# Moving the residual addition of the last stage from GpSimd to VectorE

## The chip, the cores and the metric

The kernel runs on one core of one Trainium2 chip. The metric is the device time of one execution in microseconds (us): the median of the runs of a kernel. Of each kernel one execution was also recorded by the profiler, instruction by instruction.

The engines of a core are named PE (TensorE; PEld is its weight loads), DVE (VectorE), ACT (ScalarE), POOL (GpSimd) and SP (SyncE, which here only issues DMA transfers). Each works through its own list of instructions in order, and they meet at semaphores.

## The reference, cut to what matters

The input `x` has 20000 rows of 512 floats. A graph network of two attention layers is added to it, and then a small feed-forward network (ffn) is applied to each row. The change lies in the last lines of the ffn and the addition behind it:

```python
h = jax.nn.relu(jnp.einsum('bsd,bfd->bsf', x, W1m) + b1m[:, None, :])
out = jnp.einsum('bsf,bdf->bsd', h, W2m) + b2m[:, None, :]
res = x + out
mu = res.mean(axis=-1, keepdims=True)
var = res.var(axis=-1, keepdims=True)
return (res - mu) * jax.lax.rsqrt(var + LN_EPS) * lng + lnb
...
x = x + _L0_ffn_ref(_layernorm(x, axis=-1)[None], ...)[0]
```

Here the hidden layer `h` is 32 wide, everything is float32, and the last line's addition of `x` to the scaled result is the operation that is moved.

## The kernel before, in words

The kernel is a row of stages, each a block in which every engine has its own list: `transform_first`, `edge_pass` (layer 0), `transform_second`, `edge_pass` (layer 1), `gate` and `merge` (which prepare the merged weights and write the two tables that the last stage reads), and `ffn`. The change touches `ffn` alone, which begins at about 2726 us of the profiled execution and runs to its end.

`ffn` goes through the 20000 rows in 157 tiles of 128 rows (the last has 32), and in 40 groups of four tiles where the first product is concerned. In the stage's arrays `GT` is 4 (tiles in a group), `FX` and `FY` are 8 (buffers of `x1`, the loaded rows, and of `y`, the results), `FO` is 5 (PSUM banks for the second product).

Each engine's list is written by `pipeline(n, steps)`: for k from below zero to n-1 it appends, in the order given, each step for tile k + ahead. So the list `[(scale, 2), (measure, 6), (invert, 4), (low_units, 10)]` makes DVE do, in iteration k, `scale` of tile k+2, `measure` of tile k+6, `invert` of tile k+4, and, in every fourth iteration, `low_units` of the group that begins with tile k+10. The order is fixed; an instruction whose semaphore is not there yet holds all behind it on the same engine.

The way of one tile:

- SP loads a group's transposed rows into `nT` (line 1394) and a tile's rows into `x1` (line 1400).
- PE: `first` multiplies a group (line 1486, 8 matmul records for a group); `second` multiplies a tile and adds the residual of the inner layer by a product with the identity (lines 1495 and 1497). The result is in one of the five `psO` banks, so `second` of tile t waits until `centre` has read tile t-5.
- ACT `units` (line 1462) and DVE `low_units` (lines 1427 and 1429, on 32 partitions, partitions 32 to 63) make the hidden layer.
- DVE `measure`: `bn_stats` from PSUM (line 1436) and `bn_aggr` (line 1439).
- ACT `root`: a square root of 128x1 (line 1468).
- DVE `invert`: reciprocal of 128x1 (line 1444), and a `scalar_tensor_tensor` of 128x1 (line 1446) that multiplies two columns of one small tile.
- ACT `centre` (line 1474): PSUM to `y`, 128x512.
- DVE `scale` (line 1451): `y` times `lng`, 128x512, both operands in SBUF.
- POOL `final` (line 1417): `y` plus `x1`, 128x512, both operands in SBUF. It is the only work of POOL in this stage.
- SP `store` (line 1405): waits for `final` of the tile and writes `y` to the output. SP's own order is load_T (17 tiles ahead), load (5 ahead), store (0); `load` of tile t waits for `final` of tile t-8, and `centre` of tile t waits for the store of tile t-8.

Of the kernel before, what the change touches and what calls it, by code (L numbers as in the profile page):

```python
# [10 lines left out]
ALU = mybir.AluOpType  # L11
# [30 lines left out]
FX = 8  # L42
FY = 8
# [3 lines left out]
def pipeline(n, steps):  # L47

    for k in range(-max(a for _, a in steps), n):
        for step, ahead in steps:  # L50
            if 0 <= k + ahead < n:
                step(k + ahead)


def need(eng, sem, value):

    if value > 0:
        eng.wait_ge(sem, value)
# [30 lines left out]
def group(nc, c, name, products, **rings):  # L89

    s = {p: c.enter_context(nc.semaphore(f"{name}_{p}")) for p in products.split()}
    for p, n in rings.items():
        s[p] = [c.enter_context(nc.semaphore(f"{name}_{p}{u}")) for u in range(n)]
    c.callback(lambda: clear(nc, [q for v in s.values() for q in (v if type(v) is list else [v])]))
    return s


def build(nc, x, xT, xT_rest, src, dst, w, out):
# [19 lines left out]
    with ctx:  # L118
# [35 lines left out]
        with ExitStack() as c:  # L154
            def sb(name, shape, dt=F32):
                return c.enter_context(nc.sbuf_tensor(name, shape, dt))

            g["ln_g"], g["ln_b"] = sb("ln_g", [P, D]), sb("ln_b", [P, D])
            g["w1m"], g["b1m"] = sb("w1m", [P, KC, 3, F]), sb("b1m", [3 * F, 1])
            g["w2parts"], g["hidden"] = sb("w2parts", [FS, D], F32R), sb("hidden", [FS, 2, GT * P], F32R)  # L160
            g["mean"] = sb("mean", [P, KC])
            with ExitStack() as c2:
                inputs = merge_inputs(nc, c2, w, g)
                gate(nc, g, inputs)
                merge(nc, g, inputs)
            ffn(nc, out, g)
# [1187 lines left out]
def ffn(nc, out, g):  # L1354
# [3 lines left out]
    n_tiles, n_full, n_rest = g["n_tiles"], g["n_full"], g["n_rest"]  # L1358
# [5 lines left out]
    def size(t):  # L1364
        return P if t < n_full else n_rest

    def width(q):
        return min(N - q * GT * P, GT * P)

    def group_at(t, step):  # L1370

        if t % GT == 0:
            step(t // GT)

    with ExitStack() as c:  # L1375
        def sb(name, shape):
            return c.enter_context(nc.sbuf_tensor("f_" + name, shape, F32))
# [3 lines left out]
        x1 = sb("x1", [P, FX, D])  # L1381
        y = sb("y", [P, FY, D])
        st6, mv = sb("st6", [P, 2, 6]), sb("mv", [P, MR, 2])
        s = group(nc, c, "f", "first units full hidden second stats aggregated scale inverted offset centred scaled final",
                  loaded=FX, loaded_T=5, stored=FY)
        block = c.enter_context(nc.Block())

        @block.sync
        def _(sp):
            def load_T(t):  # L1390
                def step(q):
                    n, u = width(q), q % 5
                    need(sp, s["second"], (q - 4) * GT)
                    sp.dma_start(nT[:, u, :, 0:n], nT_table[q, :, :, 0:n]).then_inc(s["loaded_T"][u], 16)
                group_at(t, step)

            def load(t):
                r, u = size(t), t % FX
                need(sp, s["final"], t - FX + 1)
                sp.dma_start(x1[0:r, u, :], x1_table[t * P:t * P + r, :]).then_inc(s["loaded"][u], 16)  # L1400

            def store(t):
                r, u = size(t), t % FY
                sp.wait_ge(s["final"], t + 1)
                sp.dma_start(out[t * P:t * P + r, :], y[0:r, u, :]).then_inc(s["stored"][u], 16)

            pipeline(n_tiles, [(load_T, 17), (load, 5), (store, 0)])
            for u in range(FY):
                sp.wait_ge(s["stored"][u], 16 * len(range(u, n_tiles, FY)))

        @block.gpsimd
        def _(pool):
            def final(t):
                r, u = size(t), t % FY
                pool.wait_ge(s["scaled"], t + 1)
                pool.wait_ge(s["loaded"][t % FX], 16 * (t // FX + 1))  # L1416
                pool.tensor_tensor(y[0:r, u, :], y[0:r, u, :], x1[0:r, t % FX, :], ALU.add).then_inc(s["final"], 1)  # L1417

            pipeline(n_tiles, [(final, 0)])

        @block.vector
        def _(dve):
            def low_units(t):
                def step(q):
                    n, b, low = width(q), q % 2, slice(F, 2 * F)
                    dve.wait_ge(s["units"], q + 1)
                    dve.tensor_scalar(full[low, b, 0:n], psH[b][low, 0:n], b1m[low, 0:1], 0.0, ALU.add, ALU.max).then_inc(s["full"], 1)  # L1427
                    dve.wait_ge(s["full"], q + 1)
                    dve.tensor_tensor(hidden[low, b, 0:n], full[low, b, 0:n], hidden[low, b, 0:n].bitcast(F32),  # L1429
                                      ALU.subtract).then_inc(s["hidden"], 1)  # L1430
                group_at(t, step)

            def measure(t):
                r, b = size(t), t % 2
                dve.wait_ge(s["second"], t + 1)
                dve.bn_stats(st6[0:r, b, :], psO[t % FO][0:r, :]).then_inc(s["stats"], 1)  # L1436
                dve.wait_ge(s["stats"], t + 1)
                need(dve, s["centred"], t - MR + 1)
                dve.bn_aggr(mv[0:r, t % MR, :], st6[0:r, b, :]).then_inc(s["aggregated"], 1)  # L1439

            def invert(t):
                m = mv[0:size(t), t % MR, :]
                dve.wait_ge(s["scale"], t + 1)
                dve.reciprocal(m[:, 1:2], m[:, 1:2]).then_inc(s["inverted"], 1)  # L1444
                dve.wait_ge(s["inverted"], t + 1)
                dve.scalar_tensor_tensor(m[:, 0:1], m[:, 0:1], -1.0, m[:, 1:2], ALU.mult, ALU.mult).then_inc(s["offset"], 1)  # L1446

            def scale(t):
                r, u = size(t), t % FY
                dve.wait_ge(s["centred"], t + 1)  # L1450
                dve.tensor_tensor(y[0:r, u, :], y[0:r, u, :], lng[0:r, :], ALU.mult).then_inc(s["scaled"], 1)  # L1451

            pipeline(n_tiles, [(scale, 2), (measure, 6), (invert, 4), (low_units, 10)])

        @block.scalar
        def _(act):
# [82 lines left out]
```

## Time and profile before

| what | value |
|---|---|
| median of 3 runs | 3123.32 us (3123.16 to 3124.56) |
| the profiled execution, its own time | 3123.16 us |
| its span in the profile | 3121.4 us |
| busy over the whole span | PE 85%, DVE 84%, ACT 54%, POOL 45% |
| mean granted TensorE clock | 0.936 of full speed |
| first and last start of `final` | 2747.0 and 3115.1 us |

The profiled execution's own time is 1.8 us more than its span: the span runs from the first to the last recorded piece of work. A share of busy time over the whole span says little about the last stage, since the stages have different limits; the sections below read that stage alone. Short instructions of DVE begin before the one ahead of them has fully ended in the records, so that what an instruction costs its engine is best read as the distance from its start to the start of the next.

### The profile page before, as it was taken

How to read it: one execution, taken by the hardware profiler on the slowest of the kernel's cores; microseconds unless marked ns; L12 is line 12 of the kernel's file. 1: busy time of each engine (PE TensorE's matmuls, PEld its weight loads, DVE VectorE, ACT ScalarE, POOL GpSimd, SP SyncE). 2: the span in 40 equal slices, each digit the busy share in tenths (PEclk: the TensorE clock that was granted, in tenths of full speed). 3: DMA queues.
4: the chain of work that ended last, by engine and by line, in shares of the span. 5: the costliest groups of instructions: out<-in, count | busy, mean ns of one | idle time of the engine just before them, and what ended most of it. 6: DMA issues, size and time to landing. Idle time of an engine off the chain costs nothing. (4 is left out here: it accounts for less than half of the span.)

```text
span 3121.4 us, 41550 instructions
## 1 busy us (share of the span) xinstructions
PE 2649.8 (85%) x11205; PEld 1805.3 (58%) x11205; DVE 2609.8 (84%) x5677; ACT 1688.5 (54%) x4291; POOL 1396.3 (45%) x1218
## 2 busy tenths in 40 slices
PE   7999998987787099999979788851999999698886
PEld 5777776433333078888854333320788888566664
DVE  7989997799999367767649999994988888389998
ACT  3545554377667433333314767673778888344444
POOL 0012220788886133333328888852333333045555
PEclk8999999999999599999989999975999999799998
DMA  8989997688887488888857888865999999289997
GB/s 321 343 303 321 318 336 286 204 224 222 226 219 187 130 269 275 270 265 266 264 197 197 222 224 221 224 164 203 379 356 349 350 343 318 88 304 334 334 334 256
DMA packets 355219, 830.72 MB, mean 266 GB/s; under 512 B 57630, under 2 KB 58176, under 8 KB 344778
## 3 DMA queue, kind: packets, MB, share of 16 engines
q1 hardware_dynamic: 265464, 622.14, 57.1%
q0 software_dynamic: 87072, 202.14, 25.6%
q10 hardware_dynamic: 2452, 3.79, 0.4%
q8 instruction: 93, 1.52, 0.2%
q14 instruction: 138, 1.13, 0.1%
HBM read 510.62 MB, written 329.28 MB: 269 GB/s over the span
## 5 line engine op out<-in xcount | busy, mean ns | idle before, releaser
L890 PE MATMUL bank<-wr,nT_e 128*128 128x512 f32 x1280 | 614.6, 625 | 25.3 <-DVE z_e L749 24.9
L1047 PE MATMUL bank<-whi,t_hi 128*128 128x512 f32 x1256 | 524.1, 417 | 24.1 <-DVE t_lo L408 24.1
L1048 PE MATMUL bank<-wlo,t_hi 128*128 128x512 f32 x1256 | 499.3, 398 | 0.0
L1049 PE MATMUL bank<-whi,t_lo 128*128 128x512 f32 x1256 | 498.0, 396 | 0.0
L890 PEld LDWEIGHTS bank<-wr,nT_e 128*128 128x128 f32 x1280 | 244.1, 201 | 286.2 <-issue 285.1
L1417 POOL TENSOR_TENSOR f_y<-f_y,f_x 128x512 f32<-128x512 f32 (+1 forms) x157 | 198.8, 1266 | 276.0 <-DVE f_y L1451 276.0
L914 POOL DMA_INDIRECT vin<-touched,node_slot x157 | 170.2, 1084 | 337.6 <-DMA vin<-rows 334.8
L914 POOL DMA_INDIRECT g_vin<-touched,node_slot x157 | 174.2, 1110 | 326.0 <-DMA g_xin<-in_x 308.6
L693 ACT ACTIVATE w_e<-vs_e,ex_e 128x128 f32<-128x128 f32 x640 | 204.3, 390 | 167.1 <-DVE acc_e L817 115.6
L1047 PEld LDWEIGHTS bank<-whi,t_hi 128*128 128x128 f32 x1256 | 237.8, 189 | 75.6 <-issue 17.6
L1049 PEld LDWEIGHTS bank<-whi,t_lo 128*128 128x128 f32 x1256 | 237.1, 189 | 58.5
L986 ACT CAST t_hi<-bank 128x512 fp32r<-128x512 f32 (+1 forms) x157 | 91.9, 585 | 328.9 <-PE bank L1049 328.9
L646 POOL DMA_INDIRECT vs_e<-rows,src_row x160 | 243.9, 1524 | 48.8 <-issue 48.8
L1237 PE MATMUL bank<-g_hi,whi 128*128 128x512 f32 (+1 forms) x640 | 264.8, 414 | 0.0
L1048 PEld LDWEIGHTS bank<-wlo,t_hi 128*128 128x128 f32 x1256 | 238.3, 190 | 45.4
L1238 PE MATMUL bank<-g_hi,wlo 128*128 128x512 f32 (+1 forms) x640 | 251.5, 393 | 0.0
L657 POOL TENSOR_TENSOR z_e<-z_e,v_att 128x512 f32<-128x512 f32 x160 | 205.1, 1282 | 103.3 <-DVE z_e L754 102.7
L1239 PE MATMUL bank<-g_lo,whi 128*128 128x512 f32 (+1 forms) x640 | 251.2, 393 | 0.0
L644 POOL DMA_INDIRECT nv_e<-rows,dst_row x160 | 172.3, 1077 | 175.8 <-POOLq L82 130.1
L882 PE MATMUL bank<-ident,nv_e 128*128 128x128 f32 x640 | 110.9, 299 | 151.5 <-DMA vs_e<-rows,src_row 145.2
L1015 DVE TENSOR_TENSOR t_lo<-bank,t_hi 128x512 fp32r<-128x512 f32 (+1 forms) x157 | 108.2, 689 | 154.4 <-PE bank L1049 154.4
L298 POOL DMA_INDIRECT ordered<-pair,place x79 | 76.2, 964 | 354.5 <-DVE place L460 354.5
(245 smaller groups left out, 6284.1 us busy)
## 6 DMA issues: line engine op xcount, KB each, us to landing
rows<-t_row SPq DMA_DIRECT2D x312, 512.0 KB, 3.9
w_e<-w_e POOLq DMA_DIRECT2D x160, 256.0 KB, 3.9
touched<-done_e SPq DMA_DIRECT2D x160, 256.0 KB, 3.2
xin<-in_x SPq DMA_DIRECT2D x156, 256.0 KB, 4.6
xTin<-in_xT SPq DMA_DIRECT2D x156, 256.0 KB, 3.5
vin<-rows SPq DMA_DIRECT2D x156, 256.0 KB, 3.9
g_vin<-rows SPq DMA_DIRECT2D x156, 256.0 KB, 5.7
g_xin<-in_x SPq DMA_DIRECT2D x156, 256.0 KB, 6.4
```

The lines of the kernel that those rows point to most:

```text
L646: pool.indirect_dma_start(vs[:, u, :], None, halves, bass.IndirectOffsetOnAxis(g["src_row"][:, t:t + 1].bitcast(U32), 0)).then_inc(got[u], 16)
L657: pool.tensor_tensor(z[:, b, 1, :], z[:, b, 1, :], att[:, :], ALU.mult).then_inc(s["product_own"], 1)
L693: act.activation(w1[:, b, h * C:(h + 1) * C], vs[:, u, h * C:(h + 1) * C], ACT.Copy, scale=probs[:, 0, h, t % G:t % G + 1])
L890: pe.matmul(psR[b][:, :], nT[:, b, cc, :], wr[:, cc, :], start=(cc == 0), stop=False)
L914: pool.indirect_dma_start(to, None, g["touched"][layer][:, :], bass.IndirectOffsetOnAxis(g["node_slot"][0:r, t:t + 1].bitcast(U32), 0), bo ...
L1047: pe.matmul(ps, hi[:, cc, :], whi[:, cc, :], start=(cc == 0), stop=False)
L1048: pe.matmul(ps, hi[:, cc, :], wlo[:, cc, :], start=False, stop=False)
L1049: last = pe.matmul(ps, lo[:, cc, :], whi[:, cc, :], start=False, stop=(cc == KC - 1))
L1237: pe.matmul(psG[cc][:, 0:n], whi[:, k, cols], hi[:, b, k, 0:n], start=(k == 0), stop=False)
L1238: pe.matmul(psG[cc][:, 0:n], wlo[:, k, cols], hi[:, b, k, 0:n], start=False, stop=False)
L1239: last = pe.matmul(psG[cc][:, 0:n], whi[:, k, cols], lo[:, b, k, 0:n], start=False, stop=(k == KC - 1))
L1417: pool.tensor_tensor(y[0:r, u, :], y[0:r, u, :], x1[0:r, t % FX, :], ALU.add).then_inc(s["final"], 1)
```

## The change

`final` leaves POOL's list, which is then empty in this block, and becomes a step of DVE's list: the same instruction with the same two waits and the same semaphore, for tile k+2 in iteration k, behind `invert` and ahead of `low_units`. Nothing else is changed.

```diff
-        @block.gpsimd
-        def _(pool):
-            def final(t):
-                r, u = size(t), t % FY
-                pool.wait_ge(s["scaled"], t + 1)
-                pool.wait_ge(s["loaded"][t % FX], 16 * (t // FX + 1))
-                pool.tensor_tensor(y[0:r, u, :], y[0:r, u, :], x1[0:r, t % FX, :], ALU.add).then_inc(s["final"], 1)
-
-            pipeline(n_tiles, [(final, 0)])
-
...
-            pipeline(n_tiles, [(scale, 2), (measure, 6), (invert, 4), (low_units, 10)])
+            def final(t):
+                r, u = size(t), t % FY
+                dve.wait_ge(s["scaled"], t + 1)
+                dve.wait_ge(s["loaded"][t % FX], 16 * (t // FX + 1))
+                dve.tensor_tensor(y[0:r, u, :], y[0:r, u, :], x1[0:r, t % FX, :], ALU.add).then_inc(s["final"], 1)
+
+            pipeline(n_tiles, [(scale, 2), (measure, 6), (invert, 4), (final, 2), (low_units, 10)])
```

## Rows read from the trace of the kernel before

**Rows 1.** Windows: length, busy us (x instructions) of PE, PEld, DVE, ACT, POOL; PEclk, DMA share, GB/s.

```profile
2850.00:2950.00 100.00, 88.44 (x470) 61.79 (x469) 95.73 (x233) 47.58 (x97) 53.26 (x43) 1.00 0.98 334
2950.00:3050.00 100.00, 89.48 (x467) 61.34 (x465) 95.74 (x233) 46.16 (x95) 53.60 (x43) 1.00 0.98 334
```

**Rows 2.** Waits from 2720 us on: who waited for whom, us in total, times, longest.

```profile
POOL f_y L1417 <- DVE f_y L1451: 276.0, 157, 105.4
...
PE bank L1495 <- ACT f_y L1474: 41.0, 75, 1.6
...
DVE f_st L1436 <- PE bank L1497: 4.3, 2, 2.4
```

**Rows 3.** Groups by line, 2745 to 3117 us: busy us, mean ns, idle before.

```profile
L1417 POOL TENSOR_TENSOR f_y<-f_y,f_x 128x512 f32<-128x512 f32 (+1 forms) x157 | 198.8, 1266 | 276.0 <-DVE f_y L1451 276.0
...
L1446 DVE SCALAR_TENSOR_TENSOR f_mv<-f_mv 128x1 f32<-128x1 f32 (+1 forms) x157 | 67.5, 430 | 5.4
```

**Rows 4.** Timeline of one iteration without `low_units`: start us, length us, engine, line.

```profile
2802.70 0.68 DVE L1451 TENSOR_TENSOR f_y<-f_y,ln_g 128x512 f32<-128x512 f32 x1
...
2803.30 0.68 DVE L1436 BATCH_NORM_STATS2 f_st<-bank 128x6 f32<-128x512 f32 x1
2803.46 1.27 POOL L1417 TENSOR_TENSOR f_y<-f_y,f_x 128x512 f32<-128x512 f32 x1 [0.69 <-DVE f_y L1451]
...
2804.29 0.46 DVE L1446 SCALAR_TENSOR_TENSOR f_mv<-f_mv 128x1 f32<-128x1 f32 x1
2804.67 0.68 DVE L1451 TENSOR_TENSOR f_y<-f_y,ln_g 128x512 f32<-128x512 f32 x1
```

**Rows 5.** Timeline of DVE at the stage's start and around a `low_units`.

```profile
2746.12 0.16 DVE L1446 SCALAR_TENSOR_TENSOR f_mv<-f_mv 128x1 f32<-128x1 f32 x1
2746.20 0.68 DVE L1451 TENSOR_TENSOR f_y<-f_y,ln_g 128x512 f32<-128x512 f32 x1
...
2749.76 0.16 DVE L1446 SCALAR_TENSOR_TENSOR f_mv<-f_mv 128x1 f32<-128x1 f32 x1
2749.95 0.74 DVE L1427 TENSOR_SCALAR f_units_full<-bank,b1m 32x512 f32<-32x512 f32 x1
...
2751.44 0.69 DVE L1451 TENSOR_TENSOR f_y<-f_y,ln_g 128x512 f32<-128x512 f32 x1
2752.16 0.70 DVE L1436 BATCH_NORM_STATS2 f_st<-bank 128x6 f32<-128x512 f32 x1
```

**Rows 6.** Timeline in the `gate` stage, where POOL issues indirect transfers.

```profile
2445.11 0.66 DVE L1198 TENSOR_TENSOR g_shifted<-g_x,ln_b 128x512 f32<-128x512 f32 x1
...
2445.68 0.68 DVE L1178 TENSOR_TENSOR g_x<-g_xin,g_vin 128x512 f32<-128x512 f32 x1
...
2446.12 1.11 POOL L914 DMA_INDIRECT g_vin<-touched,node_slot  x1 [5.07 <-DMA g_xin<-in_x]
...
2446.28 0.69 DVE L1204 TENSOR_TENSOR g_lo<-bank,g_hi 128x512 fp32r<-128x512 f32 x1
...
2447.07 0.16 DVE L1193 SCALAR_TENSOR_TENSOR g_mv<-g_mv 128x1 f32<-128x1 f32 x1
```

**Rows 7.** Timeline of the end, from 3111 us.

```profile
3111.26 1.26 POOL L1417 TENSOR_TENSOR f_y<-f_y,f_x 128x512 f32<-128x512 f32 x1 [0.70 <-DVE f_y L1451]
3111.28 1.25 DVE L1446 SCALAR_TENSOR_TENSOR f_mv<-f_mv 32x1 f32<-32x1 f32 x1
3112.45 0.67 DVE L1451 TENSOR_TENSOR f_y<-f_y,ln_g 128x512 f32<-128x512 f32 x1
...
3113.21 1.26 POOL L1417 TENSOR_TENSOR f_y<-f_y,f_x 128x512 f32<-128x512 f32 x1 [0.69 <-DVE f_y L1451]
3113.36 1.65 DVE L1451 TENSOR_TENSOR f_y<-f_y,ln_g 32x512 f32<-32x512 f32 x1 [0.24 <-ACT f_y L1474]
3115.09 1.25 POOL L1417 TENSOR_TENSOR f_y<-f_y,f_x 32x512 f32<-32x512 f32 x1 [0.62 <-DVE f_y L1451]
```

**Rows 8.** Windows of PE alone: length, busy us, PEclk, DMA share, GB/s.

```profile
3094.00:3096.00 2.00, 0.78 (x5) 0.98 0.41 143
3096.00:3098.00 2.00, 1.91 (x9) 0.50 0.76 255
```

**Rows 9.** Window in the edge pass of layer 0; columns as in Rows 1.

```profile
720.00:740.00 20.00, 14.87 (x43) 6.64 (x42) 19.79 (x30) 13.73 (x46) 16.50 (x14) 1.00 0.89 222
```

## The prediction

> **What bounds the kernel now.** I read the windows first. In two long stretches of the last stage DVE is busy 95.7 us of 100, PE 88 to 89, POOL 53 [rows 1]. A high share alone does not prove a bound, so the waits come next. Over the stage POOL waited 276.0 us for DVE's `scale`, PE waited 41.0 us in 75 places for `centre` of ACT (which itself follows DVE's `invert`), and DVE waited for PE twice, 4.3 us in total [rows 2]. So everybody waits for DVE and DVE for nobody. What is missing from 100 us of DVE are the few hundredths between an instruction and the next one that depends on it. The stage's pace is the length of DVE's list.
>
> Then the timeline of one iteration. From `scale` at 2802.70 to `scale` at 2804.67 it takes 1.97 us for a tile [rows 4]. Inside it, one instruction is odd: line 1446 works on 128x1 and lasts 0.46 us, and it ends at 2804.75. POOL's addition started at 2803.46 and lasted 1.27 us, to 2804.73. The same instruction at the start of the stage, when POOL was not adding, took 0.16 us, and the next one followed 0.08 us behind its start [rows 5]. At the end of the stage line 1446 starts 0.02 us behind POOL's start and lasts 1.25 us, as long as POOL's 1.26, and the last `scale`, on 32 partitions, starts 0.15 us behind POOL's start and lasts 1.65 us [rows 7]. `bn_stats` from PSUM, which also lies beside POOL's addition, takes 0.68 as usual [rows 4]. I read this as: a DVE instruction with two SBUF operands cannot start until POOL's addition ends. A control is the `gate` stage: line 1193 is the same operation, POOL's indirect transfer is under way (2446.12 to 2447.23), and it takes 0.16 us [rows 6]. So DVE already pays for POOL's addition, in line 1446: mean 430 ns over 157 tiles [rows 3].
>
> The SBUF page of the Trainium skill ("SBUF — State Buffer", section "SBUF: two separate sides") says that VectorE instructions with two SBUF inputs and GpSimd share a port pair that is locked for a whole instruction, and the loser blocks. The rows above agree by 1.25 against 0.16 us.
>
> **The change, part by part.** First, what it adds: 157 additions on DVE, 128x512, two SBUF operands. The nearest rows are `scale` itself, 0.68 us long, with the next instruction 0.60 us behind its start [rows 4], and the chain 1198, 1178, 1204 in `gate`, where 128x512 instructions follow each other at 0.57 and 0.60 us [rows 6]. These too carry waits for semaphores that are already there. I take 0.60: 157 x 0.60 = +94.2 us. Lower end 0.57: +89.5. Upper end 0.72, the distance behind a `scale` that stands next to a `low_units` [rows 5]: +113.0. `final` waits for `scaled` of its own tile, but `scale` stands at the head of the same iteration, with `measure` and `invert` between, more than a microsecond earlier, so that wait is free; and it waits for the load, which POOL never had to wait for.
>
> Second, what it takes away. POOL's 198.8 us of work [rows 3] lie beside DVE's and are worth nothing by themselves. But with POOL silent line 1446 falls from 430 to 160 ns: 67.5 - 157 x 0.16 = 42.4 us back. I see nothing else in the list that POOL holds up, except at the end.
>
> Third, `low_units`. Its instructions work on partitions 32 to 63, and around them the overlap of neighbours is gone: line 1446 to line 1427 is 0.19 instead of 0.08, and `scale` to `bn_stats` 0.72 instead of 0.60 [rows 5]. In every fourth iteration `final` now stands between 1446 and 1427. So 1446 gets its 0.08 back (-0.11) and `final` costs 0.72 (+0.12). That is 39 times 0.01 us, nothing.
>
> The Trainium skill ("VectorE: DVE Perf Modes", section "Two Vector instructions with no wait between them") has a model for it: an instruction whose operands start in another group of 32 partitions than the last ones did is held until all earlier ones have finished. By it only a quarter of the additions cost the full length, and the sum stays as it is.
>
> Fourth, the end. Before, the last free point is line 1446 at 3111.28; the last addition ends at 3115.09 + 1.25 = 3116.34, which is 5.06 us later [rows 7]. Afterwards, from the same point: 0.08 to `final`, 0.60 to `scale`, 0.72 to its dependent `final`, 0.60 to the last `scale`, 0.72 to the last `final`, 0.68 to its end, 3.40 us. That is 1.66 us less. The terms above have booked three additions (+1.80) and the return of line 1446 (1.25 - 0.16 = -1.09), +0.71, in that stretch. The correction is -1.66 - 0.71 = -2.4 us.
>
> Sum: 94.2 - 42.4 + 0 - 2.4 = +49.4 us. The profiled execution's own time is 3123.16 (span 3121.4), 0.16 under the median of the runs, which is no difference. Forecast 3172.6 us, 1.6% slower.
>
> What else moves: `final` of a tile ends 1.59 + 0.08 + 0.68 = 2.35 us behind the start of its `scale`, where POOL's ended 2.03 behind [rows 4]. Stores and loads on SP follow `final`, so they are 0.3 us late once, not per tile, while the tile's period grows from 2.36 to 2.67 us, and with it the room that eight buffers give. `centre` comes right behind `invert` as before. PE's slack only grows.
>
> **The rivals.**
> (a) *Line 1446 stays long.* If its 430 ns came from the wait on the reciprocal and not from POOL, nothing comes back: 3123.2 + 94.2 - 2.4 = 3215. The 0.16 with a silent POOL speaks against it. Chance 0.04.
> (b) *No overlap for the additions.* At 0.72 each, in the three of four iterations where I took 0.60, 118 x 0.12 = +14 us: 3187. `scale` shows 0.60 in the like place [rows 4]; but an added wait instruction could cost some hundredths. Chance 0.09 for coming out more than 8 us above my sum.
> (c) *DVE's gaps take up part.* DVE shows 4.3% without work [rows 1], of 368 us 16 us. Were it real slack, the time would come to about 3157. Against it: the gaps are spread over every dependent pair, as in the timeline. Chance 0.03.
> (d) *The other side: POOL's chain sets the pace and the change makes it faster.* POOL's addition, 1266 ns [rows 3], is twice as long as DVE's would be. If `scale`, `final`, store and the free buffer were the loop, DVE's shorter addition would let the stage go at PE's pace, 89% of now [rows 1]: -0.11 x 368 = -40 us, 3083 (368 us lie between the first and the last `final`). It decides only if DVE's list with the addition is shorter than the pace of now, 368.1 / 156 = 2.36 us for a tile; by the sum it is 2.36 + 49.4 / 157 = 2.67. And POOL itself waits 276.0 us for DVE [rows 2], which a bound engine does not. [...] Chance 0.01.
> (e) *TensorE's clock falls.* PE was granted 1.00 through the stage [rows 1]. Near the end, where PE had worked only 0.78 of 2 us, the next window was granted 0.50, that is 1.2 GHz [rows 8]. With the longer list PE is busy about 89 x 2.36 / 2.67 = 79 of 100 us. In the edge pass 14.87 of 20, 74%, still went at 1.00 [rows 9]. Short falls cost nothing: at half speed a stretch of PE doubles, and PE has spare time in each tile. If it stayed at 1.2 GHz all along, PE's 8.9 tenths would double to 1.78 times the present stage, 368 x 0.78 = +287, 3410; the record of other stages makes that very unlikely. Chance 0.02.
> (f) *A late load.* `final` now holds all of DVE if `x1` is late; the DMA share is 0.98 [rows 1]. POOL's waits name only DVE [rows 2], and a longer period asks less of the DMA (334 GB/s x 2.36 / 2.67 = about 295). Were the stage paced by DMA already, the additions would be hidden and the time would stay near 3123; DVE waits for no transfer, so 0.01 for that, and 0.02 for a loss of 5 to 20 us above my sum.
>
> **How the numbers follow.** The forecast holds 0.78 of the chance, from 3167 (additions at 0.57) to 3181. The rivals: (a) 0.04, (b) 0.09, (c) 0.03, (d) 0.01, (e) 0.02, (f) 0.03. The range 3166 to 3187 takes in the lower price and rival (b), and leaves out (a), (c), (d) and (e). 0.2% (6 us) is about what a measurement of this kernel can tell from no change. Slower by more than that: all but (d) and the hidden case, 0.97; the same 0.02; faster 0.01.
>
> **What the changed profile would show.** POOL empty after 2745 us; line 1446 at 160 ns in the mean; `final` on DVE at 0.68 us with its follower 0.60 behind; an iteration without `low_units` of 1.59 + 0.08 + 0.60 = 2.27 us instead of 1.97; DVE waiting for nobody; PE waiting for `centre` clearly longer than 41 us. I am wrong if line 1446 stays above 300 ns (a), if another DVE instruction grows or its followers come at 0.72 (b), if DVE waits for a transfer (f), or if PEclk in the stage falls and DVE waits for PE (e).

## The result, and the profile after

The changed kernel takes 3175.84 us in the median against 3123.94 us of the kernel before in the same session: ratio 1.0166, 95% interval 1.0145 to 1.0185. It is slower, by 1.7%. One of its four runs took 4519.93 us at a mean granted clock of 0.552 and is left out of the ratio and of this median (with it the median is 3176.69 us; the expectations below take 3176); the other three took 3173.61, 3175.84 and 3177.54 us. The profiled execution of the changed kernel took 3172.86 us (span 3171.1), 49.7 more than the profiled execution of before (3123.16), where the sum said 49.4.

In the changed kernel `final` is line 1447, `scale` 1441, `bn_stats` 1426, `bn_aggr` 1429, the reciprocal 1434, the `scalar_tensor_tensor` 1436 and `low_units` 1417 and 1419. All other stages have the same instructions. `scale` of the first tile starts at 2745.05 us instead of 2746.20 [rows 5], so what happened before the stage gave 1.15 us back, and the stage from there to the end of its last addition is 3166.42 - 2745.05 = 421.37 us against 3116.34 - 2746.20 = 370.14 us: 51.2 us more.

The windows in the middle of the stage, with the columns of [rows 1]:

```profile
2850.00:2950.00 100.00, 81.44 (x404) 55.16 (x403) 96.30 (x241) 40.76 (x83) 0.00 (x0) 0.98 0.84 289
2950.00:3050.00 100.00, 82.36 (x412) 56.89 (x411) 96.29 (x241) 41.45 (x84) 0.00 (x0) 0.97 0.85 290
3050.00:3150.00 100.00, 81.37 (x404) 58.01 (x403) 96.29 (x241) 40.37 (x83) 0.00 (x0) 0.94 0.80 269
```

DVE is as full as before (96.3 of 100 against 95.7 in [rows 1]); the other engines and the transfers have become emptier. PE falls from 88 to 82, the transfers from 334 to 290 GB/s, POOL to nothing. The groups and the waits, which answer to [rows 3] and [rows 2]:

```profile
L1447 DVE TENSOR_TENSOR f_y<-f_y,f_x 128x512 f32<-128x512 f32 (+1 forms) x157 | 108.7, 692 | 0.1
...
L1436 DVE SCALAR_TENSOR_TENSOR f_mv<-f_mv 128x1 f32<-128x1 f32 x156 | 24.8, 159 | 5.4
```

```profile
PE bank L1491 <- ACT f_y L1470: 73.8, 98, 1.7
...
DVE f_st L1426 <- PE bank L1493: 4.3, 2, 2.4
```

The 128x1 operation has fallen from 430 to 159 ns, and DVE still waits for PE 4.3 us in all, while PE's waits behind `centre` have grown from 41.0 to 73.8 us. The timeline, answering to [rows 4]: first an iteration with `low_units`, then from `scale` to `scale` one without:

```profile
2801.30 0.68 DVE L1441 TENSOR_TENSOR f_y<-f_y,ln_g 128x512 f32<-128x512 f32 x1
2801.91 0.69 DVE L1426 BATCH_NORM_STATS2 f_st<-bank 128x6 f32<-128x512 f32 x1
...
2802.90 0.16 DVE L1436 SCALAR_TENSOR_TENSOR f_mv<-f_mv 128x1 f32<-128x1 f32 x1
2802.98 0.69 DVE L1447 TENSOR_TENSOR f_y<-f_y,f_x 128x512 f32<-128x512 f32 x1
2803.70 0.74 DVE L1417 TENSOR_SCALAR f_units_full<-bank,b1m 32x512 f32<-32x512 f32 x1
...
2807.60 0.69 DVE L1441 TENSOR_TENSOR f_y<-f_y,ln_g 128x512 f32<-128x512 f32 x1
...
2809.27 0.69 DVE L1447 TENSOR_TENSOR f_y<-f_y,f_x 128x512 f32<-128x512 f32 x1
2809.88 0.69 DVE L1441 TENSOR_TENSOR f_y<-f_y,ln_g 128x512 f32<-128x512 f32 x1
```

From `scale` to `scale` it is now 2.28 us (2807.60 to 2809.88), before 1.97. The addition follows 0.08 us behind the start of the 128x1 operation. The next `scale` starts 0.61 us behind the start of the addition; where `low_units` comes next, it is 0.72 us. The end, answering to [rows 7]:

```profile
3163.02 0.15 DVE L1436 SCALAR_TENSOR_TENSOR f_mv<-f_mv 32x1 f32<-32x1 f32 x1
3163.10 0.69 DVE L1447 TENSOR_TENSOR f_y<-f_y,f_x 128x512 f32<-128x512 f32 x1
...
3163.71 0.69 DVE L1441 TENSOR_TENSOR f_y<-f_y,ln_g 128x512 f32<-128x512 f32 x1
3164.43 0.69 DVE L1447 TENSOR_TENSOR f_y<-f_y,f_x 128x512 f32<-128x512 f32 x1
3165.04 0.67 DVE L1441 TENSOR_TENSOR f_y<-f_y,ln_g 32x512 f32<-32x512 f32 x1
3165.74 0.68 DVE L1447 TENSOR_TENSOR f_y<-f_y,f_x 32x512 f32<-32x512 f32 x1
```

From the last 128x1 operation to the end of the last addition it is 3.40 us, before 5.06.

### The profile page after: what moved, and what is told of

The parts are those of the page before. It is cut to its first block and busy times, and to the rows that moved or that the text cites. A ratio compares the mean times of both kernels' runs of the same rounds, so it can differ in the third digit from the quotient of the medians.

```text
span 3171.1 us, 41550 instructions
## 1 busy us (share of the span) xinstructions
PE 2669.1 (84%) x11205; PEld 1815.5 (57%) x11205; DVE 2662.8 (84%) x5834; ACT 1689.2 (53%) x4291; POOL 1200.7 (38%) x1061
## 5 line engine op out<-in xcount | busy, mean ns | idle before, releaser
L1470 ACT ACTIVATE f_y<-bank,f_mv 128x512 f32<-128x512 f32 (+1 forms) x157 | 122.0, 777 | 246.1 <-DVE f_mv L1436 246.1
```

## The experiments

Three questions were open. Does the time follow the length of DVE's list? Is it POOL's addition that lengthens the 128x1 operation, or its own wait or the handing over of `y`? And where would the stage's pace come from if DVE were relieved? Ratios are against the kernel before in the same session.

**Half the addition.**

```diff
-dve.tensor_tensor(y[0:r, u, :], y[0:r, u, :], x1[0:r, t % FX, :], ALU.add).then_inc(s["final"], 1)
+dve.tensor_tensor(y[0:r, u, 0:D // 2], y[0:r, u, 0:D // 2], x1[0:r, t % FX, 0:D // 2], ALU.add).then_inc(s["final"], 1)
```

> The changed kernel, but the addition on VectorE covers only the first 256 of the 512 columns (the other half of x is left out). Theory (VectorE's list is the stage's pace, and the addition costs its length): 256 columns less at 0.96 columns per ns-like step, that is half of the roughly 0.53 us that grow with the width, 0.27 us x 157 = -42 us against the changed kernel's 3176: about 3134, with the additions 0.42 us long. Rival (the loss comes from a wait or from the order, not from the length of the addition): no change, about 3176.

Measured: 3133.57 us, ratio 1.0030 (1.0018 to 1.0043). The addition is 0.43 us long and `scale` follows 0.35 us behind its start:

```profile
2899.70 0.43 DVE L1447 TENSOR_TENSOR f_y<-f_y,f_x 128x256 f32<-128x256 f32 x1
2900.05 0.68 DVE L1441 TENSOR_TENSOR f_y<-f_y,ln_g 128x512 f32<-128x512 f32 x1
```

0.26 us less for each of 157 tiles is 41 us, and 42 are gone (3175.84 - 3133.57). The loss is the length of the addition in DVE's list.

**POOL adds something nobody needs.** The changed kernel gets a POOL list again (the spare tiles and their first filling are left out here):

```diff
+            def again(t):
+                pool.wait_ge(s["scaled"], t + 1)
+                pool.wait_ge(s["spare"], t + 1)
+                pool.tensor_tensor(spare[:, 0, :], spare[:, 1, :], spare[:, 2, :], ALU.add).then_inc(s["spare"], 1)
...
+            pipeline(n_tiles, [(again, 0)])
```

> The changed kernel, and POOL also makes an addition of 128x512 behind each scale, on spare tiles that no other engine reads or waits for (it waits for its own last one, so that no two of its writes overlap). Theory (POOL's addition holds back VectorE instructions with two SBUF operands until it ends): the 128x1 scalar_tensor_tensor goes back from 0.16 to about 0.43 us, 157 x 0.27 = +42 us against the changed kernel's 3176: about 3218. Rival (the 0.43 us before came from VectorE's own wait on the reciprocal or from the handing over of y): no change, about 3176.

Measured: 3219.76 us, ratio 1.0302 (1.0285 to 1.0319). Here line 1452 is `scale`, 1447 the 128x1 operation and 1458 the real addition:

```profile
2899.68 0.68 DVE L1452 TENSOR_TENSOR f_y<-f_y,ln_g 128x512 f32<-128x512 f32 x1
...
2900.44 1.27 POOL L1417 TENSOR_TENSOR f_spare<-f_spare 128x512 f32<-128x512 f32 x1 [1.30 <-DVE f_y L1452]
...
2901.27 0.46 DVE L1447 SCALAR_TENSOR_TENSOR f_mv<-f_mv 128x1 f32<-128x1 f32 x1
2901.65 0.68 DVE L1458 TENSOR_TENSOR f_y<-f_y,f_x 128x512 f32<-128x512 f32 x1
```

POOL ends at 2901.71, the 128x1 operation at 2901.73. POOL waits for `scale`, but DVE reads none of the spare tiles and waits for none of POOL's semaphores, and yet the mean of the 128x1 operation is back at 431 ns and the ratio is 0.0136 above the changed kernel's 1.0166, which is 42.5 us. This is the price of POOL's addition to DVE, measured by itself.

**POOL copies instead of adding.** As `spare_add2`, with this operation in its place:

```diff
-                pool.tensor_tensor(spare[:, 0, :], spare[:, 1, :], spare[:, 2, :], ALU.add).then_inc(s["spare"], 1)
+                pool.tensor_copy(spare[:, 3:5, :], spare[:, 1:3, :]).then_inc(s["spare"], 1)
```

> As spare_add2, but POOL's spare work is a copy of 128x1024, which has one SBUF input. Its length is not known from any trace here. Theory (any POOL instruction that reads SBUF holds VectorE's two-operand instructions to its end): if the copy ends more than 1.6 us behind the start of scale, the 128x1 operation lasts until the copy's end, and the time grows with it, up to spare_add2's; if it ends earlier, nothing changes. Rival (only POOL's two-input instructions hold): the 128x1 operation stays at 0.16 us whatever the copy's length, 3176.

Measured: 3182.81 us, ratio 1.0185 (1.0168 to 1.0202). The copy of 128x1024 takes 1.04 us:

```profile
2898.49 0.68 DVE L1452 TENSOR_TENSOR f_y<-f_y,ln_g 128x512 f32<-128x512 f32 x1
...
2899.23 1.04 POOL L1417 COPY f_spare<-f_spare 128x1024 f32<-128x1024 f32 x1 [1.27 <-DVE f_y L1452]
...
2900.07 0.21 DVE L1447 SCALAR_TENSOR_TENSOR f_mv<-f_mv 128x1 f32<-128x1 f32 x1
2900.20 0.68 DVE L1458 TENSOR_TENSOR f_y<-f_y,f_x 128x512 f32<-128x512 f32 x1
```

It ends at 2900.27, 1.78 us behind the start of `scale`, and the 128x1 operation ends at 2900.28, 0.05 us later than it would. Over the whole stage the mean of the 128x1 operation is 203 ns instead of 159, 157 x 0.044 = 6.9 us, and the median is 7.0 us above the changed kernel's. The trace holds a control of its own: behind a `low_units` the 128x1 operation starts 0.12 us later, too late to be caught, and in all 38 such tiles it is 0.16 us long; of the other 118 it is longer in 116. So a POOL operation with one SBUF input holds as well, by as much as it overlaps.

**The addition directly behind its `scale`.**

```diff
-pipeline(n_tiles, [(scale, 2), (measure, 6), (invert, 4), (final, 2), (low_units, 10)])
+pipeline(n_tiles, [(scale, 2), (final, 2), (measure, 6), (invert, 4), (low_units, 10)])
```

> The changed kernel with the addition directly behind the scaling of the same tile, on whose end it must wait, in place of behind invert. Theory (an independent VectorE instruction follows 0.60 us behind a 128x512 one, a dependent one 0.72): +0.11 us x 157 = +17 us against the changed kernel: about 3193. Rival (the overlap is an artefact of the records and only the sum of the work counts): 3176.

Measured: 3192.28 us, ratio 1.0218 (1.0201 to 1.0235).

```profile
2901.30 0.68 DVE L1441 TENSOR_TENSOR f_y<-f_y,ln_g 128x512 f32<-128x512 f32 x1
2902.01 0.69 DVE L1447 TENSOR_TENSOR f_y<-f_y,f_x 128x512 f32<-128x512 f32 x1
2902.62 0.69 DVE L1426 BATCH_NORM_STATS2 f_st<-bank 128x6 f32<-128x512 f32 x1
```

The same work costs 16 us more when one instruction waits for its neighbour: 0.71 us to the dependent one, 0.61 to the independent one.

**Almost no addition.** One column instead of 512; the rest of `x` is not added.

```diff
-dve.tensor_tensor(y[0:r, u, :], y[0:r, u, :], x1[0:r, t % FX, :], ALU.add).then_inc(s["final"], 1)
+dve.tensor_tensor(y[0:r, u, 0:1], y[0:r, u, 0:1], x1[0:r, t % FX, 0:1], ALU.add).then_inc(s["final"], 1)
```

> The changed kernel with an addition of one column only (the rest of the addition of x is left out), so that VectorE's list is at 8.4 us for four tiles and POOL is silent. Theory: VectorE is no longer the pace. If PE is next (8.84 us for four tiles against 9.47 in the kernel before) the time is about 3100; if the transfers are next (their share was 0.98 before) it is about 3117, and the trace then shows waits for a transfer or for the store. Rival (VectorE was never the limit): about 3176.

Measured: 3094.46 us, ratio 0.9904 (0.9887 to 0.9920). Neither limit that I had named took hold: 3094 is under both. Two `low_units`, one behind the other, show the pace, four tiles in 8.73 us:

```profile
2985.43 0.74 DVE L1417 TENSOR_SCALAR f_units_full<-bank,b1m 32x512 f32<-32x512 f32 x1 [0.23 <-issue]
...
2994.16 0.74 DVE L1417 TENSOR_SCALAR f_units_full<-bank,b1m 32x512 f32<-32x512 f32 x1
```

I had counted DVE's list at 8.4 us. It is 8.7, because the one-column addition still takes 0.08 us in three tiles of four and 0.20 us ahead of `low_units` (mean distances to the next instruction in the trace), of which the 128x1 operation gives 0.11 back there. From 2745 us on DVE waits less than 3 us in all for any other engine or transfer, so it still sets the pace.

**The kernel before, with one SBUF tensor in `invert`.**

```diff
-dve.scalar_tensor_tensor(m[:, 0:1], m[:, 0:1], -1.0, m[:, 1:2], ALU.mult, ALU.mult).then_inc(s["offset"], 1)
+dve.tensor_scalar(m[:, 0:1], m[:, 0:1], -1.0, m[:, 1:2], ALU.mult, ALU.mult).then_inc(s["offset"], 1)
```

> The kernel before, with the 128x1 operation of invert written as a tensor_scalar, which has one SBUF tensor and a pointer scalar in place of two SBUF tensors. Theory (the hold passes to the next two-operand instruction): the 128x1 operation takes 0.16 us, and in three of four iterations scale, the next instruction with two SBUF operands, is held instead, to about the same moment (its record grows from 0.68 to about 0.95 us); only where low_units follows is the 0.3 us gained. 39 x 0.3 = -12 us, up to 8 us more if handing over is shorter: 3104 to 3113. Rival (the pace is the plain sum of VectorE's durations): -42 us, cut off at PE's pace, about 3100, with scale still at 0.68 us. If the pointer scalar counts as a second operand, nothing changes: 3124.

Measured: 3107.64 us, ratio 0.9942 (0.9929 to 0.9956).

```profile
2899.36 1.26 POOL L1417 TENSOR_TENSOR f_y<-f_y,f_x 128x512 f32<-128x512 f32 x1 [0.63 <-DVE f_y L1451]
...
2900.19 0.21 DVE L1446 TENSOR_SCALAR f_mv<-f_mv 128x1 f32<-128x1 f32 x1
2900.32 0.85 DVE L1451 TENSOR_TENSOR f_y<-f_y,ln_g 128x512 f32<-128x512 f32 x1
```

The 128x1 operation is no longer held (0.21 us, ending at 2900.40 while POOL adds until 2900.62), and `scale` is held in its place: 0.85 us instead of 0.68. It ends at 2901.17, 0.55 us behind POOL's end. Only part of the 0.27 us comes back in a tile.

**The kernel before, with `lng` in PSUM.** Bank 7 is free in this stage.

```diff
-dve.tensor_tensor(y[0:r, u, :], y[0:r, u, :], lng[0:r, :], ALU.mult).then_inc(s["scaled"], 1)
+dve.tensor_tensor(y[0:r, u, :], y[0:r, u, :], banks[7][0:r, :], ALU.mult).then_inc(s["scaled"], 1)
...
+            dve.tensor_copy(banks[7][:, :], lng[:, :]).then_inc(s["placed"], 1)
+            dve.wait_ge(s["placed"], 1)
```

> The kernel before, with lng copied once to the free PSUM bank and read from there by scale, so that scale has one SBUF operand and one in PSUM. Theory (only two SBUF operands are held, and the pace is set by scale, then POOL's addition, then the held 128x1 operation): the 128x1 operation is still held until POOL ends, and the time does not change: 3124 +- 3. Rival (scale itself is slowed or held by POOL all along): faster by 5 to 20 us.

Measured: 3124.36 us, ratio 0.9995 (0.9986 to 1.0004), no change. Over the whole stage:

```profile
L1446 DVE SCALAR_TENSOR_TENSOR f_mv<-f_mv 128x1 f32<-128x1 f32 (+1 forms) x157 | 72.1, 459 | 5.4
```

The 128x1 operation is held as before, and 29 ns longer in the mean than the 430 of [rows 3], 4.6 us in all. With the operand in PSUM `bn_stats` follows `scale` 0.12 us sooner behind each of the 38 `low_units`, also 4.6 us: what DVE's list gained, the hold took back.

**Both edits.**

> The kernel before with both edits: tensor_scalar in invert, and lng in PSUM for scale, so that of VectorE's list only line 1429 has two SBUF operands. Theory: VectorE no longer meets POOL's addition at all, its list falls from 9.47 to about 8.4 us for four tiles, and the next limit sets the pace: PE at 8.84 us gives about 3100, the transfers (share 0.98 before) about 3117. Rival (the hold on the 128x1 operation was not from POOL): 3124.

Measured: 3085.12 us, ratio 0.9874 (0.9859 to 0.9889). It leaves nothing of the computation out and beats both kernels, with the addition left on POOL.

```profile
2899.33 0.68 DVE L1451 TENSOR_TENSOR f_y<-f_y,bank 128x512 f32<-128x512 f32 x1
...
2900.09 1.27 POOL L1417 TENSOR_TENSOR f_y<-f_y,f_x 128x512 f32<-128x512 f32 x1 [0.45 <-DVE f_y L1451]
...
2900.91 0.21 DVE L1446 TENSOR_SCALAR f_mv<-f_mv 128x1 f32<-128x1 f32 x1
2901.04 0.68 DVE L1451 TENSOR_TENSOR f_y<-f_y,bank 128x512 f32<-128x512 f32 x1
```

`scale` starts at 2901.04, 0.32 us before POOL's end, and takes 0.68 us as if POOL were silent. The Trainium skill ("SBUF — State Buffer", section "Who interferes with whom") says that a VectorE instruction with at most one SBUF input, outside the modes that use both ports, does not contend with GpSimd; the trace agrees for `scale` and for the 128x1 operation. The window in the middle of the stage, and two `low_units`:

```profile
2850.00:2950.00 100.00, 96.42 (x526) 68.25 (x525) 95.56 (x260) 52.03 (x106) 59.76 (x48) 1.00 1.02 372
```

```profile
2989.34 0.74 DVE L1427 TENSOR_SCALAR f_units_full<-bank,b1m 32x512 f32<-32x512 f32 x1
2997.81 0.74 DVE L1427 TENSOR_SCALAR f_units_full<-bank,b1m 32x512 f32<-32x512 f32 x1
```

Four tiles take 8.47 us, and one scale follows another in 1.71 us. The gain passes both limits of the expectation. The transfers, at a share of 0.98 before, carry 372 GB/s instead of 334, and PE goes below the 8.84 us that I had taken as its pace. That figure was too high: in the kernel before four tiles took 9.47 us and PE was busy in 89% of it, 8.4 us. The expectation of the mechanism holds, that of the next limit does not: DVE's list is still the pace.

**The changed kernel, with `lng` in PSUM.** The edit of `psum_gain`, made to the changed kernel.

> The changed kernel with lng in the free PSUM bank, read there by scale. Theory (with POOL silent nothing is held, so where scale's operand lies does not matter for that): no change but for the distance from scale to bn_stats behind a low_units, which falls from 0.72 to 0.60 us, since the last PSUM read before bn_stats then starts at partition 0: 38 x 0.12 = -4.6 us, about 3171. Rival (two SBUF operands are slow in themselves on VectorE): scale's distance falls below 0.60 us and the time falls by more than 10 us.

Measured: 3170.95 us, ratio 1.0147 (1.0130 to 1.0164), 4.9 us under the changed kernel. The intervals of the two ratios overlap, so the time alone does not show the gain; the trace does. `bn_stats` follows `scale` by 0.60 us behind a `low_units` too:

```profile
2806.89 0.69 DVE L1441 TENSOR_TENSOR f_y<-f_y,bank 128x512 f32<-128x512 f32 x1
2807.50 0.69 DVE L1426 BATCH_NORM_STATS2 f_st<-bank 128x6 f32<-128x512 f32 x1
```

Elsewhere no distance moved by more than 0.01 us; with POOL silent it is worth nothing by itself to spare an SBUF operand. The Trainium skill ("VectorE: DVE Perf Modes", section "Two Vector instructions with no wait between them") looks at where the last read of PSUM and that of SBUF began, each by itself; by it the PSUM read of `scale` at partition 0 sets `bn_stats` free, and the trace agrees.

## Why the prediction was right

**The bound.** DVE waited for PE 4.3 us before and 4.3 us after, and from 2745 us on its recorded waits for others stay under 3 us in each of the eleven kernels. `half_add` shows it most directly: half the width, 42 us less. One phrase of the prediction was too strong: "DVE for nobody". The hold on line 1446 is a wait for POOL; the view of the waits does not list it, and the windows count it as busy. Of DVE's time in the stage before, 42 us were this hold, which the prediction did book, as a term of its own.

**The addition, 157 x 0.60 = 94.2.** The changed trace has the addition 0.61 us ahead of `scale` in the iterations without `low_units` and 0.72 ahead of `low_units`, as booked. The hundredth above 0.60 is about 1 us over the stage.

**The 128x1 operation, -42.4.** 67.5 us of busy time went to 24.8 (156 of 157 are in the trace), -42.5 with the missing one. That POOL's addition was the cause was read from ends that coincide, which they do in 152 of the 157 tiles to within 0.02 us; `spare_add2` now shows it, at +42.5 us with unrelated tiles. Rival (a) is out. The control that the prediction took from `gate` was weaker than it says: line 1193 at 2447.07 and POOL's indirect transfer both end at 2447.23 [rows 6], so a hold would have looked the same. Other places in `gate` do decide it; in 29 of them POOL's transfer ends 0.17 to 0.81 us behind line 1193, which is 0.16 to 0.19 us long all the same, as here:

```profile
2375.57 1.00 POOL L914 DMA_INDIRECT g_vin<-touched,node_slot  x1 [1.24 <-DMA g_xin<-in_x]
2375.70 0.16 DVE L1193 SCALAR_TENSOR_TENSOR g_mv<-g_mv 128x1 f32<-128x1 f32 x1
```

**`low_units`, nothing.** 0.08 and 0.72 as said. `behind_scale` shows that the order behind `invert` mattered: rival (b)'s 0.72 is real for a dependent neighbour, and the order of the change avoids it.

**The end, -2.4.** 3.40 us from the start of the last 128x1 operation, to the hundredth.

**The sum.** +49.4 forecast, +49.7 between the two profiled executions, +51.2 in the stage itself, of which the 1.15 us by which the stage began earlier gave part back. So the closeness to 0.3 us is in part luck; the stage itself is 1.8 us above the sum. About 1 us of that is the addition's hundredth, and 157 x 0.005 = 0.8 us is `bn_stats`, which the sum had left as it was and which is a little longer in the changed kernel:

```profile
L1436 DVE BATCH_NORM_STATS2 f_st<-bank 128x6 f32<-128x512 f32 (+1 forms) x154 | 106.0, 689 | 3.0 <-PE bank L1497 1.9
L1426 DVE BATCH_NORM_STATS2 f_st<-bank 128x6 f32<-128x512 f32 x153 | 106.2, 694 | 3.0 <-PE bank L1493 1.9
```

The first line is of the kernel before, the second of the changed one; why it is longer is not shown. The medians differ by 51.9 us, and the changed kernel's own runs spread by 3.9 us.

**TensorE's clock.** Rival (e) half came: the granted clock in the stage's windows fell from 1.00 to 0.98, 0.97 and 0.94 as PE's busy share fell to 82. It cost nothing, since DVE did not wait for PE any longer than before. PE was busy 82 of 100 us where 79 had been forecast. Rivals (c) and (f) did not come, and (d), a faster kernel, did not either; but a part of its thought was right, as the next paragraph says.

**What was not foreseen.** The prediction treated the hold as a tax on one instruction. `one_input` and `psum_gain` show it as a loop: `scale`, the handing to POOL, POOL's addition, and then whichever DVE instruction next has two SBUF operands, with the next `scale` behind or in it. In [rows 4] POOL starts 0.76 us behind `scale`, adds for 1.27, and the next `scale` starts 0.06 us before its end: 1.97 us. DVE's own list, without the hold, would take 1.59 + 0.08 = 1.67. So in the iterations without `low_units` the old pace did go through POOL's addition, as rival (d) had it, though back over the hold and not over a free buffer; and POOL's 276.0 us of waiting do not speak against that, since POOL waits in such a loop too. That did not alter the forecast, as the change silences POOL altogether and DVE's list with the addition is longer than the loop was (2.28 us), but it decides what to do instead. And I took the share of the transfers (0.98) and PE's 8.84 us for near limits in two expectations; both gave way.

## What to carry to other kernels

Before work is moved to an engine, ask which engine the others wait for: here it was the faster place for the instruction (0.69 against 1.27 us) but the one full list, and 94 us went in for 42 back. If an operation of a side engine lengthens a tiny instruction of the full engine, compare their ends in the timeline; when they coincide, keep the work where it is and change the operands of the held instructions instead. Take all of them at once, as removing one passes the hold to the next: alone the two edits gave 0.9942 and 0.9995 of the time, together 0.9874.

## What the runs showed of the hardware

- A POOL addition or copy in SBUF holds a DVE instruction with two SBUF tensors that starts beside it. A held 128x1 operation ends 0.01 to 0.02 us behind POOL's end (`before`, `spare_add2`, `spare_copy`), a held `scale` of 512 columns 0.55 us behind it (`one_input`). DVE instructions that read PSUM, one SBUF tensor and one in PSUM (`scale` in `both`), or one SBUF tensor and a pointer scalar (`tensor_scalar`, 128x1, 0.21 us) are not held. POOL's issue of an indirect transfer does not hold the 128x1 operation (0.16 to 0.19 us in 29 places of `gate`).
- The `tensor_scalar` costs 0.13 us to the next instruction where the free `scalar_tensor_tensor` costs 0.08; it pays only where there is a hold to avoid.
- A transfer share of 0.98 is not a limit by itself: the same stage went on to 372 GB/s with no wait of DVE for a transfer.
